# Earlier x transfers, quantising spread over single tiles, weight sums moved between ScalarE and VectorE, and attention outputs one place later, in a fused linear-attention and BitNet layer

### What is the reference?

```python
xn = _layernorm(x, axis=-1)                       # x: 2 x 4096 x 2048
# attention branch, 16 heads of 128, causal
q, k, v = (xn @ Wq.T), (xn @ Wk.T), (xn @ Wv.T)
q = _feature_map(q, gamma, beta); k = _feature_map(k, gamma, beta)   # layer norm of q*gamma+beta in each head
attn = jnp.where(mask, jnp.einsum('bqhd,bkhd->bhqk', q * D ** (-0.5), k) ** 2, 0.0)
o = jnp.einsum('bhqk,bkhd->bqhd', attn, v) / (jnp.sum(attn, axis=-1) + EPS)
attn_out = o @ Wo.T
# feed-forward branch on the same xn
def weight_quant(w):
    scale = 1.0 / jnp.clip(jnp.mean(jnp.abs(w)), 1e-05, None)
    return jnp.clip(jnp.round(w * scale), -1, 1) / scale
def activation_quant(x):
    scale = 127.0 / jnp.clip(jnp.max(jnp.abs(x), axis=-1, keepdims=True), 1e-05, None)
    return jnp.clip(jnp.round(x * scale), -128, 127) / scale
def bit_linear(x, w, g):                          # g: norm weight
    return activation_quant(rms_norm(x, g)) @ weight_quant(w).T
gate, up = jnp.split(bit_linear(xn, gate_w, gate_norm_w), 2, axis=-1)   # gate_w: 11264 x 2048
ffn_out = bit_linear(gate * jax.nn.sigmoid(gate) * up, down_w, down_norm_w)   # down_w: 2048 x 5632
out = x + attn_out + ffn_out
```

### What was edited?

- The identity and the first two tiles of x are fetched first; the four small constants follow at tile 16, TensorE's first work waits for the identity alone, and the second column block of value weights is fetched only after the second tile of x.
- Layer norm runs two tiles ahead of the transposition instead of one. In the last eight tiles of stage one all products of block 0 come before those of block 1.
- 56 weight pieces are fetched and summed on ScalarE in stage one, two with each tile from the fifth on; 48 remain in stage 1b, one at a time; the 160 others are all summed on VectorE in the attention, from four buffers instead of two.
- In stage 1b the square root of the own tiles' norm, their transposition and their copies are placed by single tiles (every six) instead of by groups of four; VectorE's copy of one own tile comes inside the quantising of the next, and two of the four weight folds come before the last.
- In the attention, the products with the values follow their scores three places behind instead of two, with six buffers for the squares instead of four.

```diff
--- before.py
+++ after.py
@@ -200,7 +201,7 @@
     vt = [sb(f"vt{i}", 512, BF16, es_2) for i in range(4)]
-    s2 = [sb(f"s2{i}", 512, BF16, es_2) for i in range(4)]
+    s2 = [sb(f"s2{i}", 512, BF16, es_2) for i in range(6)]
     lnz = sb("lnz", 512, F32, es_2)
@@ -269,16 +270,22 @@
         P1 += [("V", c, 1), ("T", 4 + c)]
-    for j in range(1, NG):
+    for j in range(1, NG - 2):
         for c in range(8):
             P1.append(("V", 4 * j + c % 4, c // 4))
-            if c % 2 and j + 1 < NG:
+            if c % 2:
                 P1.append(("T", 4 * (j + 1) + c // 2))
-    P1B = [(b, j) for b in (2, 3) for j in range(NG)]
-    XQ_AT = [2, 3, 5, 6, 8, 9, 11, 12]
-    XQ_OF = {k: s for s, k in enumerate(XQ_AT)}
-    XQ_FROM = {0: 0, **{k + 1: s + 1 for s, k in enumerate(XQ_AT[:-1])}}
+    for c in range(4):
+        P1 += [("V", 4 * (NG - 2) + c, 0), ("T", 4 * (NG - 1) + c)]
+    P1 += [("V", 4 * (NG - 1) + c, 0) for c in range(4)]
+    P1 += [("V", 4 * j + c, 1) for j in (NG - 2, NG - 1) for c in range(4)]
+    V_STORES = [(t // 4, b) for kind, t, b in [(i + (0,))[:3] for i in P1] if kind == "V" and t % 4 == 3]
+    V_STORES += [(j, b) for b in (2, 3) for j in range(NG)]
+    P1B = [(t, b) for b in (2, 3) for t in range(NT)]
+    DEV_AT = {c: s for s, c in enumerate((3, 9, 15, 21, 27, 33, 39, 47))}
+    XQ_AT = {c: s for s, c in enumerate((8, 14, 20, 26, 32, 38, 44, 52))}
@@ -292,6 +299,8 @@
     TH_BLOCK = 14 * NG + 1
+    LAG = 3
+    NS2 = 6
     SEQ = [("v", 0, 0, 0)]
@@ -323,23 +332,25 @@
-        if x >= 3 and SEQ[x - 3][0] == "s":
-            _, n, half, slot = SEQ[x - 3]
+        if x > LAG and SEQ[x - LAG - 1][0] == "s":
+            _, n, half, slot = SEQ[x - LAG - 1]
             if n % NG == 4 * half + 3 and slot == 3:
...
     abs_src = [(gwt_r, j, wabs_g) for j in range(176)] + [(dwt_r, j, wabs_d) for j in range(88)]
-    ABS_1B = [range(3 * k, 3 * k + 3) for k in range(16)]
-    ABS_V, ABS_S = {}, {}
-    a_next = 48
+    ABS_1 = {t: (2 * (t - 4), 2 * (t - 4) + 1) for t in range(4, NT)}
+    N_1 = 2 * (NT - 4)
+    ABS_1B = {c: N_1 + c - c // 4 for c in range(64) if c % 4 < 3}
+    N_S = N_1 + 48
+    ABS_V = {}
+    a_next = N_S
     for n in range(14 * NG):
-        ABS_V[n] = a_next
-        a_next += 1
-        if n % 14 != 13:
-            ABS_S[n] = a_next
-            a_next += 1
+        ABS_V[n] = list(range(a_next, min(a_next + (2 if n % NG >= 4 else 1), len(abs_src))))
+        a_next += len(ABS_V[n])
     assert a_next == len(abs_src)
@@ -370,50 +381,57 @@
     def sync_program(sp):
+        at["ident"] = s_id.did(sp.dma_start(out=ident[:], in_=identin), 16)
         at["x", 0] = s_x[0].did(sp.dma_start(out=xf[0][:], in_=xfull[0:128, :]), 16)
-        s_misc.did(sp.dma_start(out=ident[:], in_=identin), 16)
         at["x", 1] = s_x[1].did(sp.dma_start(out=xf[1][:], in_=xfull[128:256, :]), 16)
-        s_misc.did(sp.dma_start(out=maskb[:], in_=maskin), 16)
-        s_misc.did(sp.dma_start(out=gamb[:], in_=gamin), 16)
-        s_misc.did(sp.dma_start(out=betb[:], in_=betin), 16)
-        at["misc"] = s_misc.did(sp.dma_start(out=betc[:], in_=betcin), 16)
...
-            j, b = (i // 2, i % 2) if i < 16 else (i % 8, 2 + (i - 16) // 8)
+            j, b = V_STORES[i]
             sp.wait_ge(act.h, at["vst", i])
...
+        def load_abs(a):
+            src, col, _ = abs_src[a]
+            if a >= N_S + 4:
+                sp.wait_ge(dve.h, at["abs", a - 4])
+            elif a >= N_S:
+                sp.wait_ge(act.h, at["abs", N_S - 1])
+            elif a >= 2:
+                sp.wait_ge(act.h, at["abs", a - 2])
+            k = (a - N_S) % 4 if a >= N_S else a % 2
+            at["abs_in", a] = s_abs[k].did(sp.dma_start(
+                out=wfp[k][:], in_=src[:, col * 1024:(col + 1) * 1024]), 16)
         late = None
+        order = {key: i for i, key in enumerate(V_STORES)}
         for item in P1:
+            if item == ("T", 16):
+                s_misc.did(sp.dma_start(out=maskb[:], in_=maskin), 16)
+                s_misc.did(sp.dma_start(out=gamb[:], in_=gamin), 16)
+                s_misc.did(sp.dma_start(out=betb[:], in_=betin), 16)
+                at["misc"] = s_misc.did(sp.dma_start(out=betc[:], in_=betcin), 16)
             if item[0] == "T" and item[1] + 2 < NT:
...
                     sp.dma_start(out=xf[t % 2][:], in_=xfull[(t + 2) * 128:(t + 3) * 128, :]), 16)
+            if item[0] == "T" and item[1] in ABS_1:
+                for a in ABS_1[item[1]]:
+                    load_abs(a)
             if item[0] == "V":
...
                 if item[1] % 4 == 3:
-                    late = 2 * (item[1] // 4) + item[2]
+                    late = order[item[1] // 4, item[2]]
         sp.wait_ge(dve.h, at["ln", NT - 1])
...
         store_v(15)
-        def load_abs(a):
-            src, col, _ = abs_src[a]
-            if a >= 2 and a - 2 in on_vector:
-                sp.wait_ge(dve.h, at["abs", a - 2])
-            elif a >= 2:
-                sp.wait_ge(act.h, at["abs", a - 2])
-            at["abs_in", a] = s_abs[a % 2].did(sp.dma_start(
-                out=wfp[a % 2][:], in_=src[:, col * 1024:(col + 1) * 1024]), 16)
-        on_vector = set(ABS_V.values())
@@ -430,19 +448,19 @@
-        for k in range(16):
-            for a in ABS_1B[k]:
-                load_abs(a)
-            if k:
-                store_v(16 + k - 1)
-            if k - 1 in XQ_OF:
-                store_xq(XQ_OF[k - 1])
-            if k == 9:
+        for c, (t, b) in enumerate(P1B):
+            if c in ABS_1B:
+                load_abs(ABS_1B[c])
+            if c % 4 == 3 and c > 4:
+                store_v(16 + c // 4 - 1)
+            if c - 2 in XQ_AT:
+                store_xq(XQ_AT[c - 2])
+            if c == 36:
                 sp.wait_ge(pe.h, at["v_mm", NT - 1, 2])
...
                 load_w(1)
-        load_w(2)
-        load_w(3)
+            if c in (50, 53):
+                load_w(2 if c == 50 else 3)
         store_v(31)
@@ -467,10 +485,13 @@
         load_w(5)
-        load_abs(48)
-        load_abs(49)
+        for a in range(N_S, N_S + 4):
+            load_abs(a)
         for n in range(NB):
             h, j = divmod(n, NG)
+            for a in ABS_V.get(n - 1, ()):
+                if a + 4 < len(abs_src):
+                    load_abs(a + 4)
             if n + 3 < NB:
@@ -577,6 +595,7 @@
         load_wv(0, None)
+        po.wait_ge(s_x[1].h, at["x", 1])
         load_wv(1, None)
@@ -642,7 +660,7 @@
     def tensor_program(te):
-        te.wait_ge(s_misc.h, at["misc"])
+        te.wait_ge(s_id.h, at["ident"])
         te.wait_ge(dve.h, at["memset"])
@@ -692,11 +710,10 @@
                 values(item[1], item[2])
-        for k, (b, j) in enumerate(P1B):
-            for s in range(4):
-                values(4 * j + s, b)
-            if k in XQ_OF:
-                transpose_xq(XQ_OF[k])
+        for c, (t, b) in enumerate(P1B):
+            values(t, b)
+            if c in XQ_AT:
+                transpose_xq(XQ_AT[c])
@@ -780,10 +797,10 @@
                     project(key, max(0, min(16, lo - 16 * q)), max(0, min(16, hi - 16 * q)))
-            if x >= 2:
-                output(x - 2)
-        output(len(SEQ) - 2)
-        output(len(SEQ) - 1)
+            if x >= LAG:
+                output(x - LAG)
+        for x in range(len(SEQ) - LAG, len(SEQ)):
+            output(x)
         at["p2_mm"] = pe.n
@@ -915,6 +932,13 @@
+        def xq_out(s):
+            v.wait_ge(pe.h, at["xq_mm", s, 1])
+            if s:
+                v.wait_ge(s_xqw[1].h, at["xqw", s - 1])
+            own()
+            at["xq_v", s] = did(v.tensor_copy(xqst[1], tp_ps[1][:]))
         def quantise(s):
@@ -936,7 +960,7 @@
             if s:
-                v.wait_ge(pe.h, at["xq_mm", s - 1, 1])
+                xq_out(s - 1)
             else:
@@ -992,9 +1016,9 @@
             _, col, tgt = abs_src[a]
-            v.wait_ge(s_abs[a % 2].h, at["abs_in", a])
-            own()
-            at["abs", a] = did(v.reduce_sum(tgt[:, col:col + 1], wfp[a % 2][:], axis=AX.X,
+            v.wait_ge(s_abs[(a - N_S) % 4].h, at["abs_in", a])
+            own()
+            at["abs", a] = did(v.reduce_sum(tgt[:, col:col + 1], wfp[(a - N_S) % 4][:], axis=AX.X,
                                             apply_absolute_value=True))
@@ -1006,6 +1030,7 @@
         layernorm(0)
+        layernorm(1)
         for item in P1:
@@ -1014,8 +1039,8 @@
                     tp_ps[1].ap().rearrange("p (f c) -> p f c", f=8)))
-                if t + 1 < NT:
-                    layernorm(t + 1)
+                if t + 2 < NT:
+                    layernorm(t + 2)
@@ -1024,14 +1049,13 @@
         for s in range(NOWN):
+            if s == NOWN - 1:
+                fold(0)
+                fold(1)
             quantise(s)
-            v.wait_ge(pe.h, at["xq_mm", s, 1])
-            if s:
-                v.wait_ge(s_xqw[1].h, at["xqw", s - 1])
-            own()
```

(60 more changed lines are left out.)

### Where does the old version spend its time?

How to read it: one execution, slowest core, us unless ns; L and a number is a source line. 1 busy time by engine, 2 the same in 40 slices (tenths; PEclk the granted TensorE clock), 3 DMA queues, 4 the chain that set the end, 5 groups by cost and what they waited for, 6 DMA issues and landing times.

```text
span 2778.5 us, 48372 instructions; the slowest of 8 cores (2754.3 to 2778.5 us)
## 1 busy us (share of the span) xinstructions
PE 2577.2 (93%) x13186; PEld 1208.4 (43%) x13186; DVE 1560.1 (56%) x2099; ACT 1268.1 (46%) x2254; POOL 424.8 (15%) x807
## 2 busy tenths in 40 slices
PE   4999898989999989889998997999999999799999
PEld 2455344434444444444444443444444444444444
DVE  4665144435555555555555545767776754565554
ACT  1222243335555555555555556445444533443332
POOL 0000000002222222222222233111111100011110
PEclk9999999779999999999999999999999999899999
DMA  7554766545556555555655328655555566876664
GB/s 179 166 167 144 180 191 190 159 131 172 163 171 176 159 165 170 175 156 170 177 171 171 120 89 285 229 190 190 193 192 184 193 146 190 228 237 209 213 216 161
DMA packets 184378, 498.13 MB, mean 179 GB/s; under 512 B 19136, under 2 KB 64576, under 8 KB 178240
## 3 DMA queue, kind: packets, MB, share of 16 engines
q1 hardware_dynamic: 142224, 332.49, 39.7%
q0 software_dynamic: 41904, 162.55, 19.8%
HBM read 450.92 MB, written 60.82 MB: 184 GB/s over the span
## 4 chain that ended last, share of the span: by engine, by line
PE 77%; DVE 9%; DMA 7%; issue 3%; ACT 2%; POOL 1%; SPq 0%; DVEq 0%; ACTq 0%; POOLq 0%
PE v_ps L686 14%; PE j_ps L717 11%; PE gps L802 11%; PE ups L812 11%; PE d_ps L850 11%; PE j_ps L720 4%; PE s_ps L742 3%; DMA wfp<-gwt_r 3%; PE o_ps L764 3%; PE z_ps L766 3%; PE wops L828 3%; DMA wfp<-dwt_r 1%; DMA hgr<-hgscr 1%; DVE wst L952 1%; DVE wmean L954 1%
## 5 line engine op out<-in xcount | busy, mean ns | idle before, releaser
L1314 ACT ACTIVATE s<-s_ps,rk 128x512 bf16<-128x512 f32 (+3 forms) x768 | 436.1, 578 | 328.0 <-PE s_ps L742 320.9
L717 PE MATMUL j_ps<-xnT,wkf 128*128 128x512 bf16 x2048 | 567.5, 386 | 1.1 <-ACT vst L1235 1.1
L686 PE MATMUL v_ps<-wvb,xnT 128*128 128x512 bf16 x2048 | 478.6, 396 | 11.5 <-DVE xnT L1014 4.5
L603 POOL TENSOR_TENSOR s<-s,maskb 128x128 bf16<-128x128 bf16 x512 | 270.5, 531 | 911.9 <-ACT s L1314 896.6
L742 PE MATMUL s_ps<-qT,kT 128*128 128x512 bf16 (+3 forms) x768 | 256.8, 334 | 79.9 <-ACT s L1314 37.5
L686 PEld LDWEIGHTS v_ps<-wvb,xnT 128*128 128x128 bf16 x2048 | 205.7, 101 | 267.3 <-issue 83.9
L802 PE MATMUL gps<-terng,xqT 128*128 128x512 bf16 x1408 | 319.8, 380 | 0.2 <-issue 0.2
L812 PE MATMUL ups<-ternu,xqT 128*128 128x512 bf16 x1408 | 318.3, 379 | 0.0
L850 PE MATMUL d_ps<-dtern,hqT 128*128 128x512 bf16 x1408 | 304.1, 379 | 2.0 <-DVE hqT L1177 2.0
L717 PEld LDWEIGHTS j_ps<-xnT,wkf 128*128 128x128 bf16 x2048 | 198.3, 99 | 192.1 <-issue 21.1
L764 PE MATMUL o_ps<-s,vt 128*128 128x512 bf16 (+3 forms) x768 | 255.4, 333 | 22.4 <-POOL s L603 20.2
(11 more groups left out here) (117 smaller groups left out, 2714.0 us busy)
## 6 DMA issues: line engine op xcount, KB each, us to landing
wfp<-gwt_r SPq DMA_DIRECT2D x176, 512.0 KB, 5.1
wfp<-gwt_r POOLq DMA_DIRECT2D x176, 512.0 KB, 4.7
wfp<-dwt_r SPq DMA_DIRECT2D x88, 512.0 KB, 4.8
wfp<-dwt_r POOLq DMA_DIRECT2D x88, 512.0 KB, 5.8
xf<-xfull SPq DMA_DIRECT2D x32, 1024.0 KB, 6.8
hgscr<-hgb SPq DMA_DIRECT2D x88, 256.0 KB, 2.6
hgr<-hgscr SPq DMA_DIRECT2D x88, 256.0 KB, 4.2
vsc<-vst SPq DMA_DIRECT2D x32, 512.0 KB, 6.8
```

The lines of the kernel that those rows point to most:

```text
L603: at["mask", u] = pool.did(po.tensor_tensor(s2[u % 4][:, 0:128], s2[u % 4][:, 0:128], maskb[:, slot * 128:(slot + 1) * 128], ALU.mult))
L686: ins = te.matmul(v_ps[i % 4][:], xv[:, j, f, s * 128:(s + 1) * 128], wvb[m % 2][:, f * 512:(f + 1) * 512], start=(f == 0), stop=(f == 15))
L717: ins = te.matmul(j_ps[c % 2][:], wkf[h % 2][:, f * 128:(f + 1) * 128], xv[:, j, f, :], start=(f == 0), stop=(f == 15))
L1314: at["s_read", x] = did(sc.activation(s2[u % 4][:, 0:w], s_ps[x % 2][:, 0:w], ACT.Square, scale=rk[:, c + slot:c + slot + 1]))
```

### How fast was the old version?

| | us |
|---|---|
| median of 3 runs | 2765.82 |
| profiled execution, device time | 2779.98 |
| profiled execution, span of the slowest core | 2778.5 |
| TensorE busy in that span | 2577.2 (93%) |
| VectorE busy | 1560.1 (56%) |
| ScalarE busy | 1268.1 (46%) |
| GpSimd busy | 424.8 (15%) |

### What did the forecast say?

TensorE was taken to bound the kernel wherever the change acts, with its waits and lost clock to be won: 2766 - 15 - 40 - 40 + 5 = about 2676 us, range 2630 to 2720 us.

### What happened to the run time?

The edit saved 4.2% of the run time.

The changed kernel takes 2652.5 us (median of four executions) against 2769.6 us for the kernel before in the same comparison: ratio 0.9579, 95% interval 0.9551 to 0.9606, so 4.2% faster. The forecast was 2676 us, 2630 to 2720 us. Some executions, one of each four here among them, ran with one die at a lower granted clock and took longer; ratios and the ranges given for the experiments leave those out, and where a profile was hit, only cores 0 to 3 are read.

The account below looks back on a forecast made before the run.

Parts of the forecast that it names:

- 15 us at the start: First 100 us: taking off the 29.5 us wait for the last small constant wins only some 15 us.
- 40 us in stage 1b: Stage 1b: tile-by-tile root and transposition remove 17.3 us of own-tile waits, clock partly recovers, folding shortens hand-over; 40 us.
- 40 us in the attention: Attention: waits for squares (37.5 us) halve, for masks (20.2 us) nearly vanish, for VectorE's sums (10.1 us) stay; gain 40 us.
- 5 us for more transfers in stage one: Stage one: 56 more fetches of 512 KB fill the DMA share nearly to 1; costs 5 us.
- the bad case: Stage one bound by DMA, ScalarE waiting for pieces before its copies, TensorE losing 70 us; slower overall had chance 0.06.
- The opposite case: DMA-bound stage one loses 70 us, VectorE's 48 extra sums eat the attention's gain; about 2790 us, slower given 0.06.

Follow-up runs that it names:

- the first four experiments: Changed kernel with two places again (ratio 0.9798), sums put back (0.9919), or two sum buffers (0.9638); kernel before with the third place alone (0.9979).
- run 358: Not a run's label: in the kernel before, core 3 had executed 358 matmul instructions after the first 100 us; that kernel takes 2769.6 us.

### Why was the prediction right in its total and wrong in its parts?

**The total.** Forecast 2676 us (2630 to 2720 us), measured 2652.5 us. The forecast was the sum of 15 us at the start, 40 us in stage 1b, 40 us in the attention, less 5 us for more transfers in stage one. Measured on marks in the traces, the attention became 133 us shorter (from the first key projection to the first gate product 1121.4 to 988.7 us, mean of the cores), and all that lies ahead of it 6 us longer (572.3 to 578.3 us). That the total came out so near is luck: two errors, 93 us too little for the attention and 56 us too much ahead of it, partly cancelled. On the chip of the first four experiments the part ahead of the attention became longer by more: it took 590 us there with the changed kernel's program and 569 us with that of the kernel before (cores 0 to 3).

**The main cause.** The kernel is faster because TensorE no longer waits in the attention. Of the 109 us that TensorE idled there on core 3 before, 23 us were left. Before, ScalarE worked off 104 magnitude sums in its one order of work, between the squares that TensorE needs; each took about 1.2 us, and it waited another 42 us for their pieces. With only the sums put back as they were, the attention took 1097.4 us; with the sums moved and the products with the values two places behind again, 1042.6 us; with both parts 988.7 us; with neither 1121.4 us. So moving the sums is the larger part, 79 us with two places and about 110 us with three, and the third place (products with the values three places behind their scores) gives 14 to 24 us without it and 54 us with it. That the sums cost by standing in ScalarE's order follows from TensorE's waits; that 56 of their pieces also no longer go through the DMA queues in the attention was not tried apart from it. Each leaves a wait for the other to end: with the place alone TensorE's wait for masks (the masked multiply on GpSimd) fell from 21 to 2.5 us while that for ScalarE's squares rose from 31 to 62 us, and with the sums moved alone the wait for squares fell to 0.6 us while that for masks rose to 35.5 us (core 3). TensorE has one order too, and a wait that is taken away alone lets it run on into the next.

**The step that failed in the attention** was the sizing: the prediction halved the wait for squares (37.5 us), kept that for VectorE's sums, since VectorE would get 48 sums more, and left the clock out, 40 us in all. In fact squares, masks and sums all went nearly to zero: idle time fell by 86 us on core 3. VectorE's sums stopped costing anything although there are more of them; the two added buffers did not do that, for with two buffers the attention took only 6 us longer and TensorE had no wait for a sum, although VectorE waited 105 us for its pieces. Those waits were gone in each run that moved ScalarE's sums (with two places or three, with two buffers or four) and came back with them; by what path is open. And busy time fell by 40 us for the same matmuls as the granted clock went from 0.97 to 1.00, a term that the prediction had allowed only in stage 1b.

**The step that failed in stage 1b** was that placing the own tiles' root and transposition tile by tile would remove the waits for them, some 40 us. The waits stayed at 15 us (18.8 us before, core 3), others of 13 us for ScalarE's copies joined them, and the clock was 0.95 against 0.94 before on this core (the 0.89 that the forecast used was read on one of two cores that low; the other six had 0.93 or 0.94). From the first own-tile transposition to the first key projection core 3 took 217 us before and 236 us after; before, three tile products fewer lay in that stretch, some 10 us at 3.47 us each, so by this estimate the stage became about 9 us longer on that core. With the tiles every seven products instead of every six their waits fell to 1.5 us, and the stretch took 232 us as against 234 us, since the waits for copies grew. Without the 48 weight pieces of that stage it took 200 us on every core, with hardly a wait and a granted clock of 1.00. So the weight pieces held up the stage. That it is their lateness, and not their transfers or the sums themselves, is argued from the traces: ScalarE waited 74.5 us for pieces in front of its copies and roots, and in the kernel before, with as many pieces, not at all. The trace shows SyncE issuing them behind own-tile stores, at which it waited 85.8 us in seven waits; that a different place of VectorE's copy would mend it was not tried.

**The start and stage one.** The wait for the last small constant went, and the first value product came at 21 to 22 us instead of 32 to 35 us, as expected. But the 56 pieces moved into stage one took that back: after 100 us core 3 had run 358 matmul instructions before, 370 in the changed kernel, and 418 with the pieces left in the attention. Their cost was put at 5 us; on one chip the attention began 26 us later with them (590.1 against 564.4 us), and 14 us later when the changed kernel's own profile is taken. The DMA share of 0.84 there had been foreseen; that ScalarE's copies would come late even with TensorE's clock at 0.99 had been kept for the bad case. TensorE waited 19.6 us for ScalarE's copies into `xnT`, a wait that was gone with the pieces left in the attention. ScalarE's own waits for pieces were 17.7 us up to 310 us, so its 56 sums, at about 1.2 us each, are the larger part of what was put in front of those copies.

**The opposite case**, stage one bound by DMA with the clock lost and 2790 us in all, which also had VectorE's added sums hold up the attention, came only in small: the stretch from 100 to 310 us ran 1146 matmul instructions on core 3 at a clock of 0.99, against 1223 before, and no wait of TensorE in the attention was for a sum.

### What carries over to other kernels?

The price of small work on an engine that stands between two others is read from the waits that it puts into their order, not from that engine's busy share: here 104 sums of about 1.2 us, with ScalarE at 46% busy, were worth 79 us or more. When a wait is taken away, look which wait ends next in the same order of work, and judge two such changes together; one alone may show little, as the third place did (ratio 0.9979). Before filling an idle engine with transfers and sums, look at what stands behind them in its order and in that of the engine which issues the transfers.

### What did the runs show of the hardware that was not expected?

The granted clock rose as short waits went: none of the named waits in the attention before was longer than 7.0 us on core 3, most were under 3 us, and yet they went with a mean grant of 0.97; with the waits removed it was 1.00, and the busy time 40 us shorter in 1115 us. The two runs that took away one part of the waits lie between: 0.99 with the sums moved alone, 0.98 with the third place alone. In stage 1b the same is seen, 0.95 with the pieces and 1.00 without them.
